# Two hops of graph propagation: GpSimd marks the destinations of one tile of each lot

### What is the reference?

```python
def _L2_gnn_ref(x, edge_index):
    ...
    x = jax.nn.relu(x)
    loops = jnp.arange(n, dtype=edge_index.dtype)
    src = jnp.concatenate([edge_index[0], loops])
    dst = jnp.concatenate([edge_index[1], loops])
    deg = jax.ops.segment_sum(jnp.ones_like(src, dtype=x.dtype), dst, num_segments=n)
    dinv = jax.lax.rsqrt(jnp.maximum(deg, 1.0))
    norm = (dinv[src] * dinv[dst])[:, None]
    for _ in range(K):
        x = jax.ops.segment_sum(x[src] * norm, dst, num_segments=n)
    return x
...
edge_index = jnp.stack([src, dst])
x = _layernorm(x + _L0_gnn_ref(x, edge_index, edge_weight, L0_gnn_W, L0_gnn_b), axis=-1)
x = _layernorm(x + _L1_gnn_ref(x, edge_index, L1_gnn_w, L1_gnn_fc_w, L1_gnn_fc_b, L1_gnn_bias), axis=-1)
x = _layernorm(x + _L2_gnn_ref(x, edge_index), axis=-1)
x = _layernorm(x + _L3_gnn_ref(x, edge_weight, edge_attr_3, edge_index, L3_gnn_w1, L3_gnn_b1, L3_gnn_w2, L3_gnn_b2), axis=-1)
```

### Which lines change?

GpSimd gets a loop of its own over the lots of a hop. In each lot it waits for the strip's destinations and for the buffer of marks to be free, and writes the marks of the seventh tile. VectorE writes six tiles in place of seven; ScalarE still writes the eighth. TensorE, and the queue that refills a strip, wait for GpSimd's mark too. Nothing else differs.

```diff
@@ hop_sum
+            pool_hot_ready, pool_free = sem("pool_hot_ready", LOTS), sem("pool_free", 1)[0]
...
             @block.gpsimd
...
+                pool.wait_ge(numbered, 2)
+                pool.wait_ge(split, 1)
+
+                def mark_one(i, lot, first):
+                    s, half = lot // 2, lot % 2
+                    if half == 0:
+                        pool.wait_ge(nodes_in[s], (i + 1) * 16)
+                    wait_lot(pool, lot_summed, i, lot - HOTS, first)
+                    pool.sem_inc(pool_free, 1)
+                    column = (half + 1) * LOT_TILES - 2
+                    pool.tensor_scalar(hot[lot % HOTS][:, LOT_TILES - 2, :], wide_iota[:], nodes[s][:, column:column + 1],
+                                       None, ALU.is_equal).then_inc(pool_hot_ready[lot], 1)
+
+                def one_turn(i, first, last):
+                    pool.sem_clear(pool_free)
+                    for lot in range(LOTS):
+                        mark_one(i, lot, first)
+
+                turns(pool, STRIP_TURNS, one_turn)
...
                             sp.wait_ge(last_hot_ready[2 * s + 1], i)
+                            sp.wait_ge(pool_hot_ready[2 * s + 1], i)
...
                 def mark_destinations(i, lot, first):
...
-                    for j in range(LOT_TILES - 1):
+                    for j in range(LOT_TILES - 2):
...
                     wait_lot(pe, last_hot_ready, i, lot, first)
+                    wait_lot(pe, pool_hot_ready, i, lot, first)
```

### What did one profiled run look like?

The page is one execution under the profiler, slowest core; times in us unless marked ns, Lnnn a source line. Parts: engine busy times, 40 slices in busy tenths (PEclk is TensorE's granted clock), DMA queues, the critical chain, the costliest instruction groups (busy, mean ns, idle before and its releaser), DMA issues. The chain is left out here.

```text
span 19526.1 us, 384224 instructions
## 1 busy us (share of the span) xinstructions
PE 14639.1 (75%) x90401; PEld 11856.7 (61%) x90403; DVE 13477.5 (69%) x32521; ACT 8968.3 (46%) x19931; POOL 10723.9 (55%) x11492
## 2 busy tenths in 40 slices
PE   1333333338888888879986888888878888888887
PEld 1333333336666666659884555555568888888887
DVE  5111111116555555558887999899989999999999
ACT  5622222221000000039984888788855555555554
POOL 4677777775777777752211000000038888888887
PEclk9999999998777777779997999999989999999998
DMA  2222222232222222225543333233322222222223
GB/s 67 16 18 17 17 17 17 17 16 61 68 68 68 67 68 68 68 51 50 50 42 79 105 105 105 91 105 105 106 61 45 45 45 45 45 45 45 45 45 41
DMA packets 2474856, 1092.66 MB, mean 56 GB/s; under 512 B 1948758, under 2 KB 2168119, under 8 KB 2473529
## 3 DMA queue, kind: packets, MB, share of 16 engines
q1 hardware_dynamic: 1812392, 640.07, 16.0%
q0 software_dynamic: 312576, 231.97, 7.9%
q10 hardware_dynamic: 349748, 219.11, 4.8%
HBM read 997.70 MB, written 96.88 MB: 56 GB/s over the span
## 5 line engine op out<-in xcount | busy, mean ns | idle before, releaser
L2838 POOL DMA_INDIRECT conv_far<-conv_rows x3232 | 3066.7, 949 | 2859.4 <-DMA tile_ends<-ends_by_src,window_of_tile 2008.3
L1567 POOL DMA_INDIRECT rows_by_src<-push_row,push_index x3232 | 3130.0, 968 | 1006.4 <-issue 982.2
L818 POOL DMA_INDIRECT weighted_far<-in_x_dram,weighted_rows x3232 | 3054.4, 945 | 1109.9 <-issue 978.5
L896 PE MATMUL weighted_total<-weighted_message,weighted_hot 128*128 128x33 f32 x6464 | 1542.0, 404 | 2589.2 <-ACT weighted_message L940 2550.2
L1420 PE MATMUL hop_sums_ps<-hop_hots,place_i 128*96 128x512 bf16 x11904 | 2827.9, 381 | 387.5 <-issue 382.1
L896 PEld LDWEIGHTS weighted_total<-weighted_message,weighted_hot 128*128 128x128 f32 x6464 | 1438.3, 328 | 2693.7 <-issue 2693.5
L2959 PE MATMUL conv_radial_a<-radial,conv_hidden 128*128 128x256 f32 x6464 | 2666.2, 498 | 376.7 <-DVE conv_products_b L3097 300.0
L1346 DVE TENSOR_SCALAR hop_hots<-hop_wide_iota,hop_nodes 128x512 bf16<-128x512 f16 x10416 | 2842.2, 335 | 1.9 <-PE hop_sums_ps L1420 1.9
L851 DVE TENSOR_TENSOR weighted_hot<-weighted_extra,local_of_edge 128x512 f32<-128x512 f32 x808 | 558.9, 692 | 2886.7 <-PE weighted_total L896 2850.5
L1420 PEld LDWEIGHTS hop_sums_ps<-hop_hots,place_i 128*96 128x96 bf16 x11904 | 1347.1, 123 | 1383.7 <-issue 474.9
L2959 PEld LDWEIGHTS conv_radial_a<-radial,conv_hidden 128*128 128x128 f32 x6464 | 1804.1, 327 | 438.9 <-issue 428.2
(11 more groups left out here) (363 smaller groups left out, 27920.6 us busy)
## 6 DMA issues: line engine op xcount, KB each, us to landing
hop_line<-sources_of_tiles SPq DMA_DIRECT2D x744, 512.0 KB
push_line<-local_by_group ACTq DMA_DIRECT2D x808, 256.0 KB, 3.4
conv_weights<-weight_by_group SPq DMA_DIRECT2D x808, 128.0 KB
att_far_all<-rows_by_src SPq DMA_DIRECT2D x880, 80.0 KB
weighted_far<-in_x_dram,weighted_rows POOLq DMA_INDIRECT x3232, 2.4
rows_by_src<-push_row,push_index POOLq DMA_INDIRECT x3232, 2.2
conv_rows<-edges_by_dst SPq DMA_DIRECT2D x3232, 4.0 KB
conv_far<-conv_rows POOLq DMA_INDIRECT x3232
```

The source lines that it names most:

```text
L818: pool.indirect_dma_start(far[s][:, j, :], None, table, bass.IndirectOffsetOnAxis(ap=rows[s][:, j, 0:1].bitcast(I32), axis=0)).then_inc(ga ...
L896: last = pe.matmul(total[:].rearrange("p n c -> p (n c)")[:, bass.ds(at[s % SLOTS * HALVES + j // COLUMNS], width)], hot[b][:, j, :], mess ...
L1567: pool.indirect_dma_start(k.rows_by_src, bass.IndirectOffsetOnAxis(ap=index[s][:, j:j + 1], axis=0), row[s][:, j, :], None).then_inc(writt ...
L2838: pool.indirect_dma_start(far[s][:, j, :], None, k.conv_dram, bass.IndirectOffsetOnAxis(ap=rows[s][:, j, 0:1].bitcast(I32), axis=0)).then_ ...
```

### How fast was the old version?

| | |
|---|---|
| time, median of 3 runs | 19509.19 us (19505.7 to 19516.58) |
| span of the profiled execution | 19526.1 us |
| main loop of the first hop, about | 10495 to 12380 us of the span |
| main loop of the second hop, about | 12448 to 14336 us |

### What was expected?

VectorE was taken to bound the hops at 5.07 us a strip; 4.54 + 1.7 - 0.4 = 5.84 us, 0.77 us more over 744 strips, about 570 us slower: 20080 us, range 19700 to 20450.

### Faster or slower?

Slower: a run takes 5.8% more time than it did.

The changed kernel takes 20652.65 us (20635.04 to 20666.82, 4 runs) against 19512.89 us before (19505.7 to 19517.83, 4 runs): a ratio of 1.0584, 95% interval 1.0569 to 1.0599. It is 1139.8 us slower: the direction was forecast, but the amount is twice the forecast 570 us, and the time lies above the range.

What follows compares the result with a forecast made beforehand.

Steps and rivals of the forecast that it cites:

- The bound: In the hops VectorE is busy without a gap, 5.07 us a strip; TensorE's floor is near 4.5 us.
- The gain: Two marks a strip leave VectorE in the hops, 0.53 us, leaving 4.54 us; alone this would give 390 us back.
- The contention: On SBUF-to-SBUF operations GpSimd and VectorE wait for the whole of each other, so GpSimd's mark is inserted into VectorE's chain.
- The price of a mark: A GpSimd mark costs 0.85 us, two add 1.7 us a strip, less 0.4 us hidden under L1354, which reads PSUM.
- TensorE's wait is no second cost: In the hops TensorE's wait on GpSimd's new mark adds nothing, since a lot has a whole add-up of slack.

### Why was the prediction right in its direction and wrong in its size?

Here a mark is one instruction that writes the 512-column one-hot matrix of the destinations of one tile; GpSimd writes one in each of the 1488 lots of the two hops, and two lots are a strip.

**The bound.** VectorE was named as the engine that bounds the hops. That held: with a GpSimd mark that nobody waits for, VectorE stayed without idle time and its longer instructions, 883 us, were the whole loss of 891 us.

**The gain.** The prediction took 0.26 us of VectorE for a mark, 0.53 us a strip. In the kernel before, 10416 marks keep VectorE busy for 2842.2 us, 0.273 us each, which makes 406 us for 1488 marks. Right.

**The contention.** The prediction read from two overlaps before the change (an iota beside a cast, an integer operation beside a copy) that one of GpSimd and VectorE waits for the whole operation of the other, and forecast a loss from it. Right in kind. It is also what the Trainium skill says in "SBUF — State Buffer", section "Who interferes with whom": a VectorE operation in a mode with two ports and a GpSimd operation take a shared pair of ports in turns. The traces agree that they get in each other's way: VectorE's 1.65 us for six marks became 2.44 us beside a GpSimd mark of 1.70 us. They do not agree with the same section's rule that one fully blocks the other for its whole instruction, which the prediction had also inferred: VectorE lost 0.79 us to that mark, and 0.44 us a mark on the mean, where a mark takes GpSimd 1.56 us at the least. No run shows in which mode VectorE's marks ran.

**The price of a mark was mis-sized twice.** The prediction priced the mark at 0.85 us and let all of it but 0.2 us fall on VectorE, 0.65 us a mark. The mark takes 1.56 us on GpSimd at the least, almost twice as much, as the copy of 1.30 us for 625 elements and the 0.46 us of an iota were poor stand-ins for the comparison. VectorE however paid only 0.44 us a mark: its marks were lengthened by 636 us and its one-hot matrices of the sources by 26 us, 662 us over 1488 marks. By this term alone the kernel would have lost 662 - 406 = 256 us, less than forecast.

**The step that failed: that TensorE's wait is no second cost.** The prediction put this wait at nothing, because a mark has the whole time in which TensorE sums the lot before as slack. But 331 of the 1488 marks took over 3 us, 310 of them between 5 and 6 us: GpSimd was held out while VectorE's operations followed each other without a gap. TensorE waited 953 us for GpSimd, in 325 waits, and VectorE in turn 838 us for TensorE. This is the largest term of the loss and the prediction had it at zero. With one added wait in the middle of VectorE's marks, so that its chain has a gap in every lot, no GpSimd mark took over 2.5 us, TensorE did not wait for GpSimd, and the kernel took 20070.83 us against 19472.81 us before: the ratio fell from 1.0584 to 1.0306, by about 540 us. By itself the added wait only cost time, 138 us of idle VectorE. It did not lift the price of a mark: with every mark let in, VectorE paid 0.58 us for each.

**A part the prediction did not have: the clock.** After TensorE had been idle for 3.05 us the granted clock was 0.60 and 0.55, near its 1.2 GHz level, for 4 us. After such a stall its eight sums took 2.82 us in place of 1.90 us and its gathers 0.85 us in place of 0.50 us. Its sums took 2.3 us or more after 276 of its 310 idle stretches of over 2.5 us. Over both hops the mean of a sum went from 381 to 420 ns, and TensorE was busy 397 us longer with its sums (3225.0 against 2827.9 us). How VectorE's 841 us of idle time divide between the held-out marks and the lower clock that follows them was not measured apart; the added wait in VectorE's chain removed both.

**The main cause.** GpSimd's 512-column comparison cannot be had for nothing beside VectorE's chain of marks. Where it gets in, it lengthens VectorE's operations, by 662 us in all; where it is held out, TensorE waits for it and VectorE for TensorE, 841 us; against that stand 406 us saved. The sum, 1097 us, is nearly all of the 1125.5 us by which the spans differ. The waits and the loop are not the cause: with the comparison cut to 8 columns and every wait kept, the kernel took 19396.95 us against 19472.81 us before. With all waits for GpSimd taken out and the comparison kept, written to buffers that nobody reads, it took 20364.15 us. That the two engines meet at their access to SBUF is the account of the section of the Trainium skill named above; the runs show only that an operation of one lengthens or holds out that of the other.

### What carries over to other kernels?

In this kernel work moved from VectorE to GpSimd, with both engines reading and writing SBUF, did not simply run beside it: look in the trace for a place where both engines overlap, and price the move by how both stretch. A VectorE without a gap can leave GpSimd no turn for several operations, so a GpSimd operation of 0.30 us took up to 4.44 us, and anything that waits for it needs slack for the longest case, not for the mean. Where such a move must be tried, a small gap in VectorE's chain can be worth more than it costs, though here it did not make the move pay: 20070.83 us against 19472.81 us before. How much a move costs hangs on the operation: with zeros written in place of the comparison, a shorter operation that reads nothing and leaves the marks out, the kernel took 19345.95 us.

### What did the runs show of the hardware that was not expected?

- The two engines do not simply wait for the whole of each other. A GpSimd comparison of 1.56 us or more cost VectorE 0.44 us on the mean in the changed kernel, 0.58 us with the added wait and 0.59 us with the mark that nobody waits for.
- An operation of GpSimd can be held out by a row of VectorE operations, a small one too: 8 columns took between 0.30 and 4.44 us, and 512 columns 1.56 to 5.93 us. Most that were held out long were let in at VectorE's addition of a strip's sums, its one operation here that reads PSUM: 299 of the 331 marks over 3 us ended 0.5 to 0.8 us after its start, and so did all 99 of 8 columns that took over 3 us, 0.2 to 0.5 us after it. With the added wait they were let in at the gap. Whether it is the reading of PSUM that lets them in was not tested. In other places marks got in amid VectorE's; what decides this was not settled.
- A wait added to the busiest engine made the changed kernel faster, by about 540 us.
